# Compressed-interaction recommender tower on one core: weight loads of the start reordered, one spread shared by two queues

## What was changed

W1's first four chunks are asked for on ScalarE's queue after its writes of gathered rows instead of ahead of them, three more on SyncE's queue behind the first e rows, and the last after four of the spread e rows. A seventh room, in z, lets seven chunks of W1 be loaded without a wait. Only chunk 0 of W1 is converted before the first high and low parts of x, chunks 1 to 5 before the first h, and chunks 6 and 7 after it. Two chunks of W2 are converted before layer 1 of unit 0 and the other six behind steps 7, 9, 13 (three) and 18; TensorE's layer 2 of unit 0 waits for chunks as it comes to them. The spread h rows of layer 0's output for units 0 and 1 are asked for half by SyncE and half by ScalarE. The spread e rows of unit 1 are asked for after two chunks of W2 instead of after all eight.

```diff
--- before.py
+++ after.py
@@ -57,8 +57,10 @@

 CHUNK = 4
 CHUNKS = TILES1 // CHUNK
-ROOMS1 = [0, 1, 2, 3, 4, 5, 0, 1]
-ROOMS2 = [4, 5, 2, 0, 1, 2, 4, 5]
+ROOMS1 = [0, 1, 2, 3, 4, 5, 6, 0]
+ROOMS2 = [4, 5, 1, 2, 0, 1, 2, 1]
+
+SPLIT2 = {7: (2,), 9: (3,), 13: (4, 5, 6), 18: (7,)}

 ZC = 4
 ZROWS = HALF + DENSE // ZC
@@ -161,7 +163,7 @@
         w0a_st, w0b_st = (tiles_of(x[:, 2 * n:2 * n + 2, :, :].rearrange("p b t n -> p (b t n)"), TILES0) for n in range(2))
         hr1_f, hr2_f, er0_f, er1_f = flat(hr[0][:, :, :]), flat(hr[1][:, :, :]), flat(e_rep[0][:, :, :]), flat(e_rep[1][:, :, :])
         w_rooms = [tiles_of(r, CHUNK) for r in (hr2_f, flat(z[:, 2:4, :]), yraw[:, 1:3, :, :].rearrange("p l c n -> p (l c n)"), hr1_f,
-                                                er1_f, er1_f[:, CHUNK * MAPS:])]
+                                                er1_f, er1_f[:, CHUNK * MAPS:], flat(z[:, 0:2, :]))]
         wt1_sb = flat(e_near_far[:, :, :])[0:ZROWS, :].rearrange("p (c n) -> p c n", c=ZC)
         wt2_sb = er0_f[:, 0:2 * BATCH].rearrange("p (k n) -> p k n", k=H1T)

@@ -231,6 +233,12 @@
         def load_w(eng, weights, c, room):
             eng.dma_start(w_rooms[room], weights[:, c * CHUNK:(c + 1) * CHUNK, :]).then_inc(w_loaded[room], 16)

+        def load_h_rows(eng, l, gs):
+            for g in gs:
+                for h0, hn in SPREAD_H:
+                    eng.dma_start(hr[l][GM * h0:GM * (h0 + hn), g, :], h[l][GH * g + h0:GH * g + h0 + hn, :].unsqueeze(1)
+                                  .broadcast_to([hn, GM, UC])).then_inc(h_loaded[l], 16)
+
         def load_w0(eng, weights, room):

             eng.dma_start(room[0:K0].rearrange("p t n -> p (t n)"),
@@ -313,12 +321,9 @@
                     sp.dma_start(e_rep[parity][GM * h0:GM * (h0 + hn), j, :],
                                  unit_rows(half, parity, GM * j, [[0, hn], [COLS, GM]])).then_inc(e_loaded[parity][j], 16)

-            def load_h(l, unit):
+            def load_h(l, unit, gs=range(HG)):
                 after(h_made[l], unit + 1)
-                for g in range(HG):
-                    for h0, hn in SPREAD_H:
-                        sp.dma_start(hr[l][GM * h0:GM * (h0 + hn), g, :], h[l][GH * g + h0:GH * g + h0 + hn, :].unsqueeze(1)
-                                     .broadcast_to([hn, GM, UC])).then_inc(h_loaded[l], 16)
+                load_h_rows(sp, l, gs)

             sp.dma_start(ids_sb[:, :], ids).then_inc(ids_loaded, 16)
             sp.dma_start(base_sb[:, :], base).then_inc(ids_loaded, 16)
@@ -330,30 +335,35 @@
             sp.wait_ge(scratch0_written, 16 * WRITES)
             for r in range(5):
                 load_e0_row(sp, 0, 0, r, e0_loaded[0])
-            for c in range(6, CHUNKS):
-                sp.wait_ge(w1_low, c - 5)
+            for c in range(4, 7):
                 load_w(sp, w1, c, ROOMS1[c])
-            for j in range(MG):
+            for j in range(4):
                 load_e(0, 0, 0, j)
-            for c in range(3):
+            sp.wait_ge(w1_low, 1)
+            load_w(sp, w1, 7, ROOMS1[7])
+            for j in range(4, MG):
+                load_e(0, 0, 0, j)
+            sp.wait_ge(w1_low, 4)
+            load_h(0, 0, range(2))
+            for c in range(2, 4):
                 sp.wait_ge(w1_low, ROOMS1.index(ROOMS2[c]) + 1)
-                load_w(sp, w2, c, ROOMS2[c])
-            sp.wait_ge(w1_low, 4)
-            load_h(0, 0)
-            for c in range(3, 5):
-                sp.wait_ge(w1_low, CHUNKS)
                 load_w(sp, w2, c, ROOMS2[c])
             sp.wait_ge(x_ready, 2 * N0)
             load_e0(2, 1, 0)
-            for c in range(5, CHUNKS):
-                sp.wait_ge(w2_low, ROOMS2.index(ROOMS2[c]) + 1)
-                load_w(sp, w2, c, ROOMS2[c])
-            sp.wait_ge(w2_low, CHUNKS)
+            sp.wait_ge(w2_low, 2)
             for j in range(MG):
                 load_e(1, 0, 1, j)
+            sp.wait_ge(w1_low, CHUNKS)
+            load_w(sp, w2, 4, ROOMS2[4])
+            for c in range(5, 7):
+                sp.wait_ge(w2_low, c - 2)
+                load_w(sp, w2, c, ROOMS2[c])
             sp.wait_ge(x_ready, BEFORE)
-            load_h(0, 1)
+            load_h(0, 1, range(2))
+            sp.wait_ge(w2_low, 6)
+            load_w(sp, w2, 7, ROOMS2[7])
             load_h(1, 0)
+            sp.wait_ge(w2_low, CHUNKS)
             sp.dma_start(z[HALF:ZROWS, :, :], dense.rearrange("(p c) b -> p c b", c=ZC)).then_inc(top_loaded, 16)
             sp.dma_start(bt1_sb[:, :], bt1).then_inc(top_loaded, 16)
             sp.dma_start(bt2_sb[:, :], bt2).then_inc(top_loaded, 16)
@@ -451,30 +461,29 @@
             nc.vector.tensor_tensor(w0a_st[0:K0], w0a_st[0:K0], w0b_st[0:K0], ALU.add).then_inc(w0_summed, 1)
             dve.wait_ge(w0_high, 1)
             nc.vector.tensor_tensor(w[0][0:K0, :, 1, :], w0a_st[0:K0], w[0][0:K0, :, 0, :].bitcast(F32), ALU.subtract).then_inc(w0_low, 1)
-            for c in range(6):
-                w1_low_part(c)
             dve.wait_ge(w0_low, 1)
             for s in HEAD[0:N0]:
                 multiply(s)
+            w1_low_part(0)
             for s in HEAD[0:N0]:
                 low_part(s)
-            for c in range(6, CHUNKS):
+            for c in range(1, 6):
                 w1_low_part(c)
             add_halves(HEAD[N0 - 1])
             for s in HEAD[N0:2 * N0]:
                 multiply(s)
-            for c in range(3):
-                w2_low_part(c)
+            for c in range(6, CHUNKS):
+                w1_low_part(c)
             for s in HEAD[N0:2 * N0]:
                 low_part(s)
-            for c in range(3, 5):
+            for c in range(2):
                 w2_low_part(c)
             for p in range(2 * N0, len(HEAD)):
                 multiply(HEAD[p])
                 if p >= 2 * N0 + LAG:
                     low_part(HEAD[p - LAG])
-                if 1 <= p - 2 * N0 <= 3:
-                    w2_low_part(p - 2 * N0 + 4)
+                for c in SPLIT2.get(p, ()):
+                    w2_low_part(c)
                 if p >= 2 * N0 + 3 and HEAD[p - LAG - 3].last:
                     add_halves(HEAD[p - LAG - 3])
             with dve.Fori(0, LOOPS) as k:
@@ -569,34 +578,44 @@
                     between(line, p)

             load_w0(act, w0b, w0b_st)
-            for c in range(6):
-                load_w(act, w1, c, ROOMS1[c])
             act.wait_ge(w0_summed, 1)
             nc.scalar.activation(w[0][0:K0, :, 0, :], w0a_st[0:K0], ACT.Copy).then_inc(w0_high, 1)
             for c in range(GATHERS):
                 if GF * c < WRAP:
                     act.wait_ge(gathered0[c], 16)
                     write_rows(act, 0, c, FIELDS + GF * c, ROWS_E, scratch0_written)
+            for c in range(4):
+                load_w(act, w1, c, ROOMS1[c])
             act.wait_ge(bias_loaded, 16)
-            for c in range(6):
-                w1_high_part(c)
+            w1_high_part(0)
             for s in HEAD[0:N0]:
                 high_part(s)
-            for c in range(6, CHUNKS):
+            for c in range(1, 6):
                 w1_high_part(c)
             take_half(HEAD[N0 - 1])
             hidden(HEAD[N0 - 1])
-            for c in range(3):
-                w2_high_part(c)
+            act.wait_ge(w1_low, 6)
+            act.wait_ge(h_made[0], 1)
+            load_h_rows(act, 0, range(2, HG))
+            for c in range(2):
+                load_w(act, w2, c, ROOMS2[c])
+            for c in range(6, CHUNKS):
+                w1_high_part(c)
             for s in HEAD[N0:2 * N0]:
                 high_part(s)
-            for c in range(3, 5):
+            for c in range(2):
                 w2_high_part(c)
             for p in range(2 * N0, len(HEAD)):
                 high_part(HEAD[p])
+                if p == BEFORE + N0:
+
+                    act.wait_ge(w2_low, 7)
                 between(HEAD, p)
-                if p < 2 * N0 + 3:
-                    w2_high_part(p - 2 * N0 + 5)
+                if p == BEFORE:
+                    act.wait_ge(h_made[0], 2)
+                    load_h_rows(act, 0, range(2, HG))
+                for c in SPLIT2.get(p + 1, ()):
+                    w2_high_part(c)

             with act.Fori(0, LOOPS) as k:
                 run(turn_steps(LOOP_FROM - 1, k), turn_steps(LOOP_FROM, k) + turn_steps(LOOP_FROM + 1, k))
@@ -682,8 +701,8 @@
             for p, s in enumerate(HEAD):
                 if s.layer == 1 and s.unit == 0:
                     pe.wait_ge(w1_low, 2 * (s.q // 2) + 2)
-                if s.layer == 2 and s.first and s.unit == 0:
-                    pe.wait_ge(w2_low, CHUNKS)
+                if s.layer == 2 and s.unit == 0:
+                    pe.wait_ge(w2_low, 2 * (s.q // 2) + 2)
                 contract(s)
                 if p == N0 - 1:
                     turn_over(s)
```

## What the kernel has to compute

```python
# e: (512, 40, 32), rows of 40 tables taken by ids
h = inputs = e
for i, (W, bias) in enumerate([(W0, b0), (W1, b1), (W2, b2)]):     # W0: (200, 1600), W1, W2: (200, 4000)
    x = jnp.einsum('bhd,bmd->bhmd', h, inputs).reshape(B, -1, D)
    y = jax.nn.relu(jnp.einsum('oi,bid->bod', W, x) + bias[None, :, None])
    if i != n_layers - 1:
        h, direct = jnp.split(y, 2, axis=1)
    else:
        direct = y
    outs.append(direct)
z = jnp.concatenate(outs, axis=1).sum(-1)                          # (512, 400)
h = jnp.concatenate([z, dense_ctx], axis=1)
h = jnp.maximum(h @ W_top1 + b_top1, 0.0)
h = jnp.maximum(h @ W_top2 + b_top2, 0.0)
y = h @ W_top3
```

## Where the time went without the edit

| | |
|---|---|
| median of 3 runs | 2846.58 us (2844.39 to 2846.77) |
| the profiled execution | 2844.72 us, span 2843.1 us |
| PE busy | 2788.0 us, 98% |
| DVE busy | 2726.8 us, 96% |
| ACT busy | 1893.6 us, 67% |
| POOL busy | 535.3 us, 19% |
| DMA, mean over the span | 74 GB/s |
| DMA, first of 40 slices | 188 GB/s |

### Profiler output for the unedited kernel

The page is one execution under the profiler, slowest core; times in us unless marked ns, Lnnn a source line. Parts: engine busy times, 40 slices in busy tenths (PEclk is TensorE's granted clock), DMA queues, the critical chain, the costliest instruction groups (busy, mean ns, idle before and its releaser), DMA issues.

```text
span 2843.1 us, 64055 instructions
## 1 busy us (share of the span) xinstructions
PE 2788.0 (98%) x19048; PEld 2773.3 (98%) x19048; DVE 2726.8 (96%) x2516; ACT 1893.6 (67%) x5570; POOL 535.3 (19%) x457
## 2 busy tenths in 40 slices
PE   3999999999999999999999999999999999999999
PEld 2999999999999999999999999999999999999997
DVE  5999999999999999999999999999999999999994
ACT  3666666666666666676666676666666666676663
POOL 5986666666600000000000000000000000000000
PEclk8999999999999999999999999999999999999999
DMA  6333333333323323322322322322322223233220
GB/s 188 84 75 81 87 75 81 86 75 82 83 67 71 75 67 71 73 69 70 73 70 70 72 71 71 72 70 73 71 70 74 68 71 75 67 71 77 66 47 16
DMA packets 233707, 211.64 MB, mean 74 GB/s; under 512 B 35516, under 2 KB 230804, under 8 KB 233423
## 3 DMA queue, kind: packets, MB, share of 16 engines
q1 hardware_dynamic: 218409, 199.09, 29.0%
q0 software_dynamic: 13760, 7.81, 1.5%
q10 hardware_dynamic: 1362, 3.17, 0.4%
HBM read 140.47 MB, written 3.93 MB: 51 GB/s over the span
## 4 chain that ended last, share of the span: by engine, by line
PE 97%; SPq 1%; DMA 1%; DVE 0%; issue 0%; ACT 0%; ACTq 0%; DVEq 0%
PE ps L650 58%; PE ps L657 35%; PE ps L669 3%; PE ps L698 1%; DMA x<-in_w0a 0%; SPq L320 0%; SPq L313 0%; PE ps L708 0%; SPq L228 0%; DMA e_near_far<-scratch_e 0%; DVE xl L421 0%; DMA yraw<-in_w 0%; DMA scratch_e<-rows 0%; DMA hr<-hr 0%; PE ps L715 0%
## 5 line engine op out<-in xcount | busy, mean ns | idle before, releaser
L650 PE MATMUL ps<-w,xh 125*128 125x400 f32 (+1 forms) x9088 | 1877.5, 348 | 41.2 <-ACT xh L507 41.2
L507 ACT ACTIVATE xh<-x 125x1024 fp32r<-125x1024 f32 (+2 forms) x1152 | 1207.8, 1049 | 715.2 <-PE ps L657 534.7
L650 PEld LDWEIGHTS ps<-w,xh 125*128 125x128 f32 (+1 forms) x9088 | 1582.1, 189 | 43.3 <-issue 43.3
L421 DVE TENSOR_TENSOR xl<-x,xh 125x1024 fp32r<-125x1024 f32 (+2 forms) x1152 | 1387.4, 1204 | 58.6 <-PE ps L657 49.2
L414 DVE TENSOR_TENSOR x<-hr,e_rep 125x1024 f32<-125x1024 f32 x1024 | 1244.5, 1216 | 8.0 <-DMA hr<-hr 8.0
L657 PEld LDWEIGHTS ps<-w,xl 125*128 125x128 f32 (+1 forms) x9088 | 1190.3, 192 | 9.6 <-DVE xl L421 9.5
L657 PE MATMUL ps<-w,xl 125*128 125x200 f32 (+1 forms) x9088 | 1185.8, 273 | 8.9 <-DVE xl L421 8.9
L544 ACT ACTIVATE ps<-ps,bias_sb 100x32 f32<-100x32 f32 x2032 | 503.7, 248 | 0.0
L544 ACT ACTIVATION_READ_ACCUMULATOR ps<-ps,bias_sb (+1 forms) x2032 | 400.5, 197 | 0.0
L259 POOL DMA_INDIRECT rows<-in_table,idx x160 | 311.3, 1946 | 67.7 <-issue 42.5
L524 ACT ACTIVATE yraw<-ps 128x400 f32<-128x400 f32 x192 | 97.0, 505 | 177.8 <-PE ps L657 177.8
(11 more groups left out here) (40 smaller groups left out, 63.7 us busy)
## 6 DMA issues: line engine op xcount, KB each, us to landing
e_rep<-scratch_e SPq DMA_DIRECT2D x512, 120.0 KB
e_near_far<-scratch_e SPq DMA_DIRECT2D x501, 120.0 KB
hr<-hr SPq DMA_DIRECT2D x512, 80.0 KB
hr<-hr SPq DMA_DIRECT2D x512, 45.0 KB
e_rep<-scratch_e SPq DMA_DIRECT2D x512, 5.0 KB
scratch_e<-rows POOLq DMA_DIRECT2D x217, 16.0 KB, 2.2
rows<-in_table,idx POOLq DMA_INDIRECT x160, 7.6
e_rep<-in_w SPq DMA_DIRECT2D x4, 400.0 KB, 6.6
```

Of the source, the lines that this page charges most:

```text
L421: nc.vector.tensor_tensor(xl[0:s.k, s.at % LBUF, 0:s.tiles, :], x[0:s.k, s.at % XBUF, 0:s.tiles, :], xh[0:s.k, s.at % HBUF, 0:s.tiles, :]. ...
L507: nc.scalar.activation(xh[0:s.k, s.at % HBUF, 0:s.tiles, :], x[0:s.k, s.at % XBUF, 0:s.tiles, :], ACT.Copy).then_inc(xh_ready, 1)
L650: nc.tensor.matmul(ps[:, acc_bank(s.layer, c), 0:2 * MAPS], xh[0:s.k, buf_h, a, c * P:(c + 1) * P], w[s.layer][0:s.k, t, :, :].rearrange(" ...
```

## On the chip

New time over old: 0.9968, so close to no change.

The changed kernel takes 2836.18 us (2833.2 to 2839.36, 7 runs) against 2845.17 us (2843.97 to 2846.77, 7 runs): 9 us less, a ratio of 0.9968, 95% interval 0.9959 to 0.9978. The profiled execution is the longest of the seven, 2839.36 us, with a span of 2837.4 us.

What follows compares the result with a forecast made beforehand. TensorE runs without a gap from about 100 us, so only the start-up can move. Gains of 5 + 1.5 + 4, about 10.5 us, led to a likeliest time of 2836.5 us, range 2830 to 2842.

Steps and rivals of the forecast that it cites:

- The first product 5 us earlier: Start-up: W1 no longer competes with W0 and the gathered rows; e rows asked for some 4 us earlier, first product about 5 us.
- Two queues for h worth 1 to 2 us: Spread h rows before layer 1: two queues save about 3 us, less two W2 conversions ahead; counted 1 to 2 us.
- The split of W2 worth 4 us: Late W2 chunk, landing at 59.06 us, held VectorE 4.60 us; the split puts it behind later steps, counted 4 us.
- Nothing gained or lost at the second spread of h: Before 86.63 us: split queues would shorten VectorE's 5.49 us wait, but three W2 conversions stand there; counted zero.
- The sum, 10.5 us: Whole start-up: 5 for the first product, 1.5 for h on two queues, 4 for the W2 split; about 10.5 us.

## Afterwards

### Why the prediction was right, and where it was wrong

**Main cause.** The kernel became 9 us faster (ratio 0.9968) because the conversions of W2 were split over later steps. Before, VectorE, which runs its list in order, stood 4.60 us in front of a W2 chunk that was asked for late, and products of layer 1 stood behind it. With the spread of h on one queue, taking the split away cost 12.6 us (2830.59 to 2843.22 us, on two chips on which the kernel before differs by 0.3 us); with the change's two queues it cost 4.0 us (2838.00 to 2842.03 us). With W1 and h as before, the split, the seventh room and the new order of W1's conversions took 2832.68 us against 2845.61 us. The traces of these two differ by 11.9 us in span (2843.1 and 2831.2 us): 0.6 us lie before the first product, 4.0 us between it and layer 1 of unit 0, ahead of which five W2 chunks had to be loaded and converted and now two, 5.6 us between the first and the third product of layer 1, where the late chunk was, 1.6 us up to layer 1 of unit 1, and 0.1 us after it.

**What took part of it back.** Putting the spread h rows back on one queue made the changed kernel 7.4 us faster (2838.00 to 2830.59 us), with no overlap of the runs. ScalarE computes and issues from one ordered list. The four h DMAs took it 3.10 us, ahead of two W2 requests, two W1 conversions and two high parts that TensorE waited for: TensorE's wait there is 7.71 us with two queues and 3.63 us with one. The traces of the changed kernel and of the one with h on one queue differ by 8.9 us in span (2836.0 and 2827.1 us). Of these, 1.7 us lie before the first product, where the two programs do the same; 4.3 us between it and layer 1 of unit 0; 0.6 us up to layer 1 of unit 1; 0.8 us in the two steps after that, where the granted clock was 0.83 for 10 us with two queues and 1.00 with one; and 1.5 us at the very end (below). The same step with W1 asked for at the start took 2839.36 to 2832.68 us, on two chips, and there the stretch from the first product to layer 1 of unit 0 is 4.9 us shorter with one queue (24.5 to 19.6 us). The Trainium skill, page "DMA: Bandwidth & Descriptors", section "Issuing engines are not separate DMA queues", says that starting DMAs from several engines saves only the time to initiate them. The trace agrees for SyncE, whose issuing fell from 6.13 to 3.29 us; the other half became time of an engine that others waited for.

Step by step:

- *The first product 5 us earlier, since W1 no longer competes with W0 and the gathered rows.* This term was too large. In the five traces with W1 asked for later the first product comes between 24.88 and 28.81 us, in the three with W1 at the start between 28.31 and 29.41 us: 2.3 us earlier on average. Asking for W1 at the start again cost 1.4 us with two queues (2838.00 to 2839.36 us) and, on two chips, 2.1 us with one (2830.59 to 2832.68 us); neither is clear of noise. The first half of the step held: VectorE adds the parts of W0 at 9.44 us instead of 15.14 us in the profiled run, and the e rows are asked for between 14.01 and 17.43 us in four of the five traces, but at 20.37 us in the fifth, for 20.51 us before. What failed is the step from asking to product. W1's 1.6 MB moved from ahead of the gathered rows to just ahead of the e rows; where these were asked for at 14.0 to 14.2 us they took 12.3 to 13.0 us to the product, and where they were asked for at 16.5 us or later 8.3 to 8.4 us (8.9 us before). That W1's chunks are what slows them is read from the order of the transfers and wasn't tried by holding the chunks back.
- *Two queues for h worth 1 to 2 us.* Wrong in sign: they cost 7.4 us. I counted what SyncE saves and not what ScalarE would have to do later. The saving was misread as well. I took the h rows to have held the first product of layer 1 from 40.37 to 53.01 us. But the last of them had landed by 48.4 us (updates of their semaphore in the trace of the kernel before), and VectorE came to that product straight from converting two W2 chunks, with no wait of its own (timeline of the kernel before):

```profile
50.97 0.99 DVE L447 TENSOR_TENSOR w<-hr,w 128x800 fp32r<-128x800 f32 x1 [0.78 <-ACT w L517]
...
52.10 0.99 DVE L447 TENSOR_TENSOR w<-z,w 128x800 fp32r<-128x800 f32 x1
```

- *The split of W2 worth 4 us.* Right in mechanism, and 4.0 us is what it measures in the change as made. But that is the split less what the two queues take back; without them it is worth 12.6 us, since without it three more chunks are converted ahead of layer 1, the third product waits for a late one, and the second spread of h finds VectorE with nothing to do. I had counted the late chunk alone.
- *Nothing gained or lost at the second spread of h.* Held within 1 us. Three W2 conversions of 0.99 us filled a wait of 5.49 us, and layer 1 of unit 1 began 7.4 us earlier in the profiled run (79.21 us for 86.63 us), of which some 6.4 us were there at the third product of layer 1 already (about 54.5 us, the third of three that begin at 52.21 us and take 3.49 us, for 60.87 us). Part of the old wait was SyncE's: it issued unit 1's 16 spread e rows, held until all eight W2 chunks were converted, just ahead of the h rows, and asked for these at 78.66 us, though h was made by 72.6 us and the last product that read their place ended at 75.7 us. In the changed kernel the e rows go out 15 us earlier (DMA issues of SyncE, before and after):

```profile
67.32 10.79 SPq L313 DMA_DIRECT2D e_rep<-scratch_e  x16
78.66 23.66 SPq L320 DMA_DIRECT2D hr<-hr  x16
```

```profile
52.32 10.77 SPq L321 DMA_DIRECT2D e_rep<-scratch_e  x16
...
69.36 3.05 SPq L239 DMA_DIRECT2D hr<-hr  x4
```

- *The sum, 10.5 us.* It came close to 9 us by luck: an underrated split made up for an overrated place of W1 and for a loss taken as a gain.

The parts don't add up: the two queues cost 7.4 us with the split and nothing without it (2842.03 us with two, 2843.22 us with one). The traces show two reasons: without the split the late W2 chunk hides ScalarE's delay, so that the third product comes at 59.93 us with two queues and at 59.43 us with one, and at the second spread VectorE waits 3.04 us with two queues and 5.48 us with one.

The split was only ever taken away together with the new place of unit 1's e rows, so the share of these stays open. So does what belongs to the seventh room and to the new order of the W1 conversions, since neither was tried alone; without the split they gave 2.4 us together with the place of W1 (2845.61 to 2843.22 us).

### What to carry to other kernels

Put a conversion of weights where its engine would wait anyway, and ahead of nothing that doesn't need it: in an engine's ordered list a chunk asked for late costs everything behind it. Before half of a transfer's requests move to a second engine, look what that engine computes next and who waits for it; here four requests that cost SyncE nothing visible took 3.10 us out of ScalarE's list. Before a transfer is priced, look whether the engine that uses it waited for it at all: the time from asking to use can be spent on other work. When a change has several parts, take each away with and without the others, since one delay can hide another.

### What the runs showed that was not expected

The end of the kernel is not the same length in all variants, though none of them changes it. After its last full steps TensorE waits about 0.6 us for VectorE, and the 16 small matmuls that follow take 3.43 us in a trace of the changed kernel and 1.96 us in one with the spread h rows back on one queue (timelines of PE, from 2780 us):

```profile
2826.77 3.43 PE L717 MATMUL ps<-z,e_near_far 104*128 104x16 f32 x16 [0.58 <-DVE z L506]
```

```profile
2819.36 1.96 PE L712 MATMUL ps<-z,e_near_far 104*128 104x16 f32 x16 [0.58 <-DVE z L506]
```

The granted clock is 0.60 in the one and 0.91 in the other over the 5 us that end 5 us before the last instruction, so it fell from 2.4 to 1.2 GHz earlier in the one; over the last 5 us it is 0.50 in every trace. The eight traces give 1.96 and 2.20 us for the two fastest kernels and 3.24 to 3.60 us for the others. So up to 1.6 us of a difference between such kernels can lie in the clock at the end, and not where the change acts.
